# Two edits to a two-layer sequence kernel: the last token mixing in two halves, and the first mixing's keys by one product of an input that ScalarE and VectorE prepare

**Trace summary.** The page is one execution under the profiler, slowest core; times in us unless marked ns, Lnnn a source line. Parts: engine busy times, 40 slices in busy tenths (PEclk is TensorE's granted clock), DMA queues, the critical chain, the costliest instruction groups (busy, mean ns, idle before and its releaser), DMA issues.

```text
span 696.9 us, 16520 instructions
## 1 busy us (share of the span) xinstructions
PE 584.6 (84%) x6300; PEld 396.2 (57%) x6300; DVE 492.9 (71%) x1377; ACT 395.6 (57%) x716; POOL 265.5 (38%) x385
## 2 busy tenths in 40 slices
PE   1889984454498899999999786899999999999994
PEld 1667763353354454554544375778886666666663
DVE  6998957676666777677642477798875778888762
ACT  4598875620277868778688763135446344444342
POOL 7254575212153352551440141356564223333112
PEclk9999997585589999999999957999999999999996
DMA  8501122001031231230330000000000000000001
GB/s 311 132 2 33 33 93 122 1 1 44 25 70 43 30 70 28 44 71 17 56 66 6 3 1 0 1 0 1 1 1 1 1 1 16 16 16 15 16 16 31
DMA packets 35994, 25.04 MB, mean 36 GB/s; under 512 B 22298, under 2 KB 33116, under 8 KB 35532
## 3 DMA queue, kind: packets, MB, share of 16 engines
q1 hardware_dynamic: 31236, 19.24, 10.4%
q0 software_dynamic: 4032, 4.16, 3.0%
q10 hardware_dynamic: 648, 0.59, 0.3%
HBM read 10.32 MB, written 2.10 MB: 18 GB/s over the span
## 4 chain that ended last, share of the span: by engine, by line
PE 50%; issue 15%; DVE 12%; ACT 9%; POOL 8%; POOLq 3%; DVEq 2%; DMA 1%; ACTq 0%
PE ps L895 4%; POOL shared L456 4%; PE ps L1147 4%; PE ps L1152 4%; ACT shared L1243 3%; PE ps L944 3%; PE ps L1079 3%; ACT z L400 3%; PE ps L1160 2%; PE ps L1163 2%; PE ps L1120 2%; PE ps L1137 2%; PE ps L1138 2%; PE ps L874 2%; POOLq L384 2%
## 5 line engine op out<-in xcount | busy, mean ns | idle before, releaser
L1319 ACT ACTIVATE shared<-ps 128x1024 f32<-128x1024 f32 x144 | 144.7, 1024 | 49.2 <-PE ps L874 48.5
L400 ACT ACTIVATE z<-x_tile,shift,rstd 128x128 f32<-128x128 f32 (+1 forms) x160 | 65.4, 484 | 53.3 <-POOL shift L385 49.2
L895 PE MATMUL ps<-shared 128*32 128x512 f32 (+7 forms) x1024 | 78.7, 415 | 6.8 <-DVE shared L1714 6.6
L381 POOL TENSOR_TENSOR rstd<-arg,minus_half 128x4 f32<-128x4 f32 (+1 forms) x40 | 46.6, 1165 | 92.0 <-DVE arg L369 66.7
L456 POOL DMA_DIRECT2D shared<-shared x84 | 48.5, 585 | 52.8 <-PE ps L874 46.7
L874 PE MATMUL ps<-shared 36*64 36x448 bf16 (+7 forms) x1024 | 57.1, 288 | 0.0
L542 POOL TENSOR_TENSOR shared<-shared 128x512 f32<-128x512 f32 x32 | 35.5, 1109 | 40.6 <-ACT shared L1234 40.6
L643 POOL TENSOR_TENSOR shared<-shared,minus_half 128x4 f32<-128x4 f32 x16 | 16.3, 1018 | 89.2 <-DVE shared L1908 89.2
L895 PEld LDWEIGHTS ps<-shared 128*32 128x32 f32 x1024 | 25.4, 109 | 41.6 <-issue 32.0
L1243 ACT ACTIVATE shared<-shared 128x128 f32<-128x128 f32 x128 | 44.3, 495 | 0.0
L1369 ACT ACTIVATE shared<-x_tile,shared 128x128 f32<-128x128 f32 x64 | 26.3, 482 | 30.8 <-POOL shared L645 30.8
(11 more groups left out here) (216 smaller groups left out, 1457.6 us busy)
## 6 DMA issues: line engine op xcount, KB each, us to landing
shared<-shared SPq DMA_DIRECT2D x96, 48.0 KB
shared<-shared POOLq DMA_DIRECT2D x84, 48.0 KB, 3.4
shared<-in_x_blocks SPq DMA_DIRECT2D x4, 512.0 KB, 6.9
x_tile<-in_x SPq DMA_DIRECT2D x1, 2048.0 KB, 10.9
shared<-shared SPq DMA_DIRECT2D x16, 128.0 KB, 2.6
shared<-in_zeros SPq DMA_DIRECT2D x2, 1024.0 KB, 5.5
out_x<-x_tile SPq DMA_DIRECT2D x8, 256.0 KB, 2.3
late<-in_dft_f SPq DMA_DIRECT2D x1, 768.0 KB, 4.6
```

The costliest lines, as they stand in the source:

```text
L381: ins = e.tensor_tensor(rstd[q][:, 0:k, :], arg[q][:, 0:k, :], minus_half[:, 0:k * NT].rearrange("p (k i) -> p k i", k=k), ALU.pow)
L400: ins = e.activation(z[q][:, i, :], x_tile[:, tile(seq(stage, b), i)], ACT.Identity, bias=shift[q][:, i:i + 1], scale=rstd[q][:, 0, i:i + 1])
L895: ins = e.matmul(bank(4)[32 * i:32 * i + 32, KB * j:T], v_pair[q][:, j, 4 * g + i, :], pr_, start=(j == 0), stop=(j == 4))
L1319: e.activation(dst, src, ACT.Exp, scale=SCALE).then_inc(s("p_ready"), 1)
```

**Old kernel.**

| what | value |
|---|---|
| median of 3 runs | 699.66 us |
| profiled execution's own time | 699.08 us |
| its span in the profile | 696.9 us |
| TensorE busy | 584.6 us, 84% of the span |
| VectorE busy | 492.9 us, 71% |
| ScalarE busy | 395.6 us, 57% |
| GpSimd busy | 265.5 us, 38% |
| 490 to 510 us: TensorE, VectorE, ScalarE, GpSimd busy of 20.00 us | 20.00, 15.69, 10.36, 13.35 us |
| 670 to 697 us: TensorE, VectorE, ScalarE, GpSimd busy of 27.00 us | 15.58, 10.38, 7.04, 4.83 us |
| granted TensorE clock, 490 to 510 and 670 to 697 us | 1.00 and 0.79 of full speed |

**Reference program.**

```python
x = x + toeplitz(layernorm(x), t)          # update 3, "toep"
x = x + mixing(layernorm(x), W_r, W_k, W_v, mu_r, mu_k)   # first mixing
x = x + scan(layernorm(x), ...)            # gates, states by a scan over time, output product
x = x + mixing(layernorm(x), ...)          # second mixing

def mixing(x, W_r, W_k, W_v, mu_r, mu_k):
    x_prev = concatenate([zeros, x[:, :-1, :]], axis=1)
    xr = mu_r * x + (1.0 - mu_r) * x_prev
    xk = mu_k * x + (1.0 - mu_k) * x_prev
    r = sigmoid(einsum('btc,dc->btd', xr, W_r))
    k = einsum('btc,dc->btd', xk, W_k)
    k_act = square(relu(k))
    return r * einsum('btc,dc->btd', k_act, W_v)
```

**Change tried.** It does two things. (1) For the first mixing, ScalarE writes a second copy of the transposed sequence, multiplied by mu_k (mix_k), VectorE adds the earlier token times (1 - mu_k) in one instruction (key_inputs), and TensorE multiplies W_k once. The rates keep their two products. (2) The second mixing of the last sequence is done in two halves of 256 tokens, each with its own semaphores and banks, from the scan's output product on; the engines finish mixing 14 first. The last addition to x is on VectorE in place of GpSimd, and the last store is two stores of half the size.

```diff
         w_r2 = part([2, C])
-        w_k2 = part([2, C])
+        mix_k = [part([T]) for q in range(2)]
+        one_minus = part([1])
...
-            for b in range(B):
+            for b in range(B - 1):
                 e.wait_ge(s("mixed"), B + b + 1)
                 e.dma_start(od[:, b * NT:(b + 1) * NT, :],
                             x_tile[:, b * T:(b + 1) * T].rearrange("p (n c) -> p n c", c=C)).then_inc(s("out_stored"), 16)
-            e.wait_ge(s("out_stored"), 16 * B)
+            for h in range(2):
+                e.wait_ge(s("half_mixed"), h + 1)
+                some = slice((B - 1) * NT + 2 * h, (B - 1) * NT + 2 * h + 2)
+                e.dma_start(od[:, some, :], x_tile[:, C * some.start:C * some.stop].rearrange("p (n c) -> p n c", c=C)).then_inc(s("out_stored"), 16)
+            e.wait_ge(s("out_stored"), 16 * (B + 1))
...
+                    def half_rstd(h):
+                        two = slice(2 * h, 2 * h + 2)
+                        e.wait_ge(s("half_var"), h + 1)
+                        if h == 0:
+                            e.wait_ge(s("mix_z"), MIXES - 1)
+                        e.tensor_tensor(rstd_m[:, two], arg_m[:, two], minus_half[:, 0:2], ALU.pow)
+                        e.drain()
+                        e.tensor_tensor(shift_m[:, two], minus_mean_m[:, two], rstd_m[:, two], ALU.mult).then_inc(s("half_rstd"), 1)
...
+                    half_rstd(0)
+                    half_rstd(1)
+                    mix_add(MIXES - 2, 0)
...
                     def keys(k, q):
                         if k >= 1:
                             e.wait_ge(s("mix_gated"), k)
-                        if k < PRODUCTS:
-                            e.wait_ge(s("mix_front"), k + 1)
-                            e.matmul(bank(2), w_k2[:, 0, :], zT[q][:, 1:1 + T], start=True, stop=False)
-                            e.matmul(bank(2), w_k2[:, 1, :], zT[q][:, 0:T], start=False, stop=True).then_inc(s("mix_k"), 1)
-                        else:
-                            e.wait_ge(s("mix_xk"), k + 1 - PRODUCTS)
-                            e.matmul(bank(2), w_k[:, :], xkT[q][:, :], start=True, stop=True).then_inc(s("mix_k"), 1)
+                        e.wait_ge(s("mix_xk"), k + 1)
+                        e.matmul(bank(2), w_k[:, :], xkT[q][:, :], start=True, stop=True).then_inc(s("mix_k"), 1)
...
+                            rows = bank(1 if b == B - 1 and i >= 2 else 7)[:, C * i:C * i + C]
                             for j in range(MI):
-                                e.matmul(bank(7)[:, C * i:C * i + C], uT[q][:, j, P * i:P * i + P], w_od[:, j, :],
+                                e.matmul(rows, uT[q][:, j, P * i:P * i + P], w_od[:, j, :],
                                          start=(j == 0), stop=False)
                             for j in range(MI):
-                                ins = e.matmul(bank(7)[:, C * i:C * i + C], chT[q][:, j, P * i:P * i + P], w_out[:, j, :],
+                                ins = e.matmul(rows, chT[q][:, j, P * i:P * i + P], w_out[:, j, :],
                                                start=False, stop=(j == MI - 1))
+                            if b == B - 1 and i == 1:
+                                ins.then_inc(s("o_half"), 1)
+                        if b == B - 1:
+                            ins.then_inc(s("o_half"), 1)
+                            return
                         ins.then_inc(s("o_bank"), 1)
...
+                    def half_turn(h):
+                        e.wait_ge(s("half_z"), h + 1)
+                        if h == 0:
+                            e.wait_ge(s("mix_front"), MIXES - 1)
+                        else:
+                            e.wait_ge(s("half_var"), 2)
+                        for i in range(2 * h, 2 * h + 2):
+                            ins = e.transpose(bank((6, 7)[h])[:, P * i:P * i + P], zm[:, i, :], ident[:, :])
+                        ins.then_inc(s("half_turned"), 1)
+
+                    def half_keys(h):
+                        lo, hi = T // 2 * h, T // 2 * (h + 1)
+                        e.wait_ge(s("half_xk"), h + 1)
+                        e.wait_ge(s("u_ready"), MI * B)
+                        e.matmul(bank((0, 1)[h])[:, lo:hi], w_k[:, :], xkT[1][:, lo:hi], start=True, stop=True).then_inc(s("half_k"), 1)
+
+                    def half_rates(h):
+                        e.wait_ge(s("half_xr"), h + 1)
+                        if h == 0:
+                            e.wait_ge(s("mix_rsig"), MIXES - 1)
+                        for i in range(2 * h, 2 * h + 2):
+                            ins = e.matmul(bank((3, 5)[h])[:, C * i:C * i + C], xmT[1][:, P * i:P * i + P], w_r[:, :], start=True, stop=True)
+                        ins.then_inc(s("half_r"), 1)
+
+                    def half_values(h):
+                        e.wait_ge(s("half_kact"), h + 1)
+                        if h == 0:
+                            e.wait_ge(s("mix_gated"), MIXES - 1)
+                        for i in range(2 * h, 2 * h + 2):
+                            ins = e.matmul(bank((2, 4)[h])[:, C * i:C * i + C], kact[1][:, P * i:P * i + P], w_v[:, :], start=True, stop=True)
+                        ins.then_inc(s("half_v"), 1)
...
+                    values(MIXES - 2, 0)
+                    half_turn(0)
+                    half_turn(1)
+                    half_keys(0)
+                    half_rates(0)
+                    half_keys(1)
+                    half_rates(1)
+                    half_values(0)
+                    half_values(1)
...
+                        if k < PRODUCTS:
+                            if k >= 2:
+                                e.wait_ge(s("mix_xk"), k - 1)
+                            e.copy(zT[q][:, 1:1 + T], bank(6))
+                            e.activation(mix_k[q][:, :], bank(6), ACT.Copy, scale=mus[:, 1:2]).then_inc(s("mix_front"), 1)
+                        else:
+                            e.copy(zT[q][:, 1:1 + T], bank(6)).then_inc(s("mix_front"), 1)
...
+                    def half_norm(h):
+                        e.wait_ge(s("half_rstd"), h + 1)
+                        if h == 0:
+                            e.wait_ge(s("mix_turned"), MIXES - 1)
+                        for i in range(2 * h, 2 * h + 2):
+                            ins = e.activation(zm[:, i, :], x_tile[:, tile(B - 1, i)], ACT.Identity, bias=shift_m[:, i:i + 1],
+                                               scale=rstd_m[:, i:i + 1])
+                        ins.then_inc(s("half_z"), 1)
+
+                    def half_front(h):
+                        e.wait_ge(s("half_turned"), h + 1)
+                        if h == 0:
+                            e.wait_ge(s("mix_r"), MIXES - 2)
+                        lo, hi = T // 2 * h, T // 2 * (h + 1)
+                        e.copy(zT[1][:, 1 + lo:1 + hi], bank((6, 7)[h])[:, lo:hi]).then_inc(s("half_front"), 1)
+
+                    def half_keys(h):
+                        lo, hi = T // 2 * h, T // 2 * (h + 1)
+                        e.wait_ge(s("half_k"), h + 1)
+                        if h == 0:
+                            e.wait_ge(s("mix_v"), MIXES - 2)
+                        e.activation(kact[1][:, lo:hi], bank((0, 1)[h])[:, lo:hi], ACT.Relu)
+                        e.drain()
+                        e.square(kact[1][:, lo:hi], kact[1][:, lo:hi]).then_inc(s("half_kact"), 1)
+
+                    def half_rates(h):
+                        lo, hi = T // 2 * h, T // 2 * (h + 1)
+                        e.wait_ge(s("half_r"), h + 1)
+                        if h == 0:
+                            e.wait_ge(s("mix_gated"), MIXES - 2)
+                        e.activation(rsig[1][:, lo:hi], bank((3, 5)[h])[:, lo:hi], ACT.Sigmoid).then_inc(s("half_rsig"), 1)
...
+                    half_norm(0)
+                    half_norm(1)
+                    half_front(0)
+                    half_front(1)
+                    half_keys(0)
+                    half_rates(0)
+                    half_keys(1)
+                    half_rates(1)
...
-                e.tensor_scalar(w_k2[:, 0, :], w_k[:, :], mus[:, 1:2], None, ALU.mult)
-                e.drain()
-                e.tensor_tensor(w_r2[:, 1, :], w_r[:, :], w_r2[:, 0, :], ALU.subtract)
-                e.tensor_tensor(w_k2[:, 1, :], w_k[:, :], w_k2[:, 0, :], ALU.subtract).then_inc(s("scan_weights"), 1)
+                e.tensor_scalar(one_minus[:, :], mus[:, 1:2], -1.0, 1.0, ALU.mult, ALU.add)
+                e.drain()
+                e.tensor_tensor(w_r2[:, 1, :], w_r[:, :], w_r2[:, 0, :], ALU.subtract).then_inc(s("scan_weights"), 1)
...
+                    def key_inputs(k, q):
+                        e.wait_ge(s("mix_front"), k + 1)
+                        if k >= 2:
+                            e.wait_ge(s("mix_k"), k - 1)
+                        e.scalar_tensor_tensor(xkT[q][:, :], zT[q][:, 0:T], one_minus[:, :], mix_k[q][:, :], ALU.mult, ALU.add) \
```

(82 more changed lines are left out.)

**Predicted.** TensorE was taken to bound the rounds, and one serial chain through all engines the end. The rounds' 4 us plus the end's 5 us made 9 us, giving 690.7 us, range 687.5 to 694.5.

**After the run.** Run time went down by 1.2%.

The changed kernel takes 691.92 us, the median of 4 runs (689.61 to 693.56), against 699.92 us before (4 runs, 699.37 to 701.04): a ratio of 0.9881, 95% interval 0.9846 to 0.9917. The profiled execution took 689.61 us, its span is 687.8 us. That is the fastest of the four, so the span is 9.1 us shorter, while the medians differ by 8.0 us.

What follows compares the result with a forecast made beforehand.

Steps and rivals of the forecast that it cites:

- 4 us from the rounds: Rounds 1 to 8: 5.2 us from six rounds, less 0.7 us in round 7 and 0.5 us in round 1.
- The end in halves: Last sequence's second mixing: engines wait half a unit only; last addition ends near 689.2 instead of 694.22 us, 5 us saved.
- the start of its normalising: Last mixing: normalising starts near 679.6 us instead of 680.85 us, when ScalarE is done with mixing 14.
- the slow clock of the old end: Last mixing: keys and rates assumed at the slow rate seen there, 2.04 us for the 512-column product.
- 7 us for that case: At the end: if shorter idle keeps the clock up, the halves save 7 us instead of 5 us.
- TensorE bounds the rounds, and each gives 0.86 us: Dropping the second key product saves 0.86 us in each of rounds 1 to 5 and 8, 5.2 us together.
- 0.4 us of slack left to VectorE: Per round: idle of 1.33 and 0.64 us, less the 0.7 us pass and 0.86 us shorter round, leaves 0.4 us.
- VectorE is late at the start: Round 1: VectorE is late there, so another 0.5 us is taken off the rounds' gain.
- Round 6: Gives nothing: its keys start right behind the gate and would now wait for VectorE's new pass instead.
- Round 7: Loses 0.7 us: its chain runs through VectorE to the first gate product, with the new pass ahead of it.

Runs made afterwards that it cites:

- second profile of the changed kernel: The changed kernel run again unaltered, on the same chip as the other follow-up kernels: 694.0 us (4 runs, 692.33 to 696.39), ratio 0.9914.

**Why the prediction was right, and where it was off.**

The forecast was 690.7 us, 9 us less than before: 4 us from the rounds and 5 us at the end. Measured were 691.92 us, 8.0 us less (ratio 0.9881). The main cause of the outcome is the overlap of the two halves of the last sequence at the end: with the halves alone the kernel took 695.38 us against 700.87 us (ratio 0.9916), and in the changed kernel the stretch from the last output product to the end of the span went from 23.77 to 18.15 us. The keys by one product, alone, gave 698.86 against 700.87 us (0.9973), less than their 4 us.

- The end in halves: 5 us forecast, 5.62 us measured in the trace. The forecast followed the last mixing engine by engine and put the start of its normalising 6.5 us after the start of the last output product; it was 6.41 us. It put the end of the last addition at 16.1 us; it was 15.89 us. The store after it took 0.42 us less, which was not in the sum. It kept the slow clock of the old end for keys and rates: that held for three of the four groups of products (1.22, 1.06 and 1.06 us); the last rates (0.89 us) and the values were faster. What the clock gives is about 1 us either way: with the halves alone, in an execution with the clock full to the end, the stretch to the last addition took 14.90 us, 6.2 us less than before, where the forecast had 7 us for that case. With the end left whole and the last addition moved to VectorE, at nearly the clock of the changed kernel, it took 19.38 us. So of the 5.2 us from 21.09 to 15.89 us, 3.49 us are the overlap of the halves, 0.55 us the last addition on another engine, and 1.16 us a clock that was higher in one execution than in the other. Here the addition takes 0.69 us on VectorE and 1.09 to 1.26 us on GpSimd. The Trainium skill, "GPSIMD Engine Reference", section 4.1, tells to keep such additions on VectorE, GpSimd being about twice slower at two inputs, and the trace agrees in direction at 1.6 to 1.8 times.
- TensorE bounds the rounds, and each gives 0.86 us: right for rounds 1, 4, 5 and 8 in the first profile of the changed kernel (0.85 to 0.86 us each). For round 1 it depends on the execution. Of the six profiles with one key product in round 1, three had the granted clock fall there: the sixteen products of its inverse took 5.41 us instead of 3.72, and the round 11.78 us, only 0.06 us less than the 11.84 us before. The forecast counted 0.4 us of slack left to VectorE after a pass of 0.7 us. The pass took 0.78 us from its start to the next instruction's, yet the slack was there: VectorE's own work between two rounds took 10.36 us (from 486.77 to 497.13 us) while TensorE's took 10.89, so TensorE stayed the bound.
- VectorE is late at the start, 0.5 us taken off: mis-sized. Round 2 gained 0.01 us and round 3 0.53 us, a loss of 1.2 us. VectorE had been building the scan's decay rows for 2.0 us, and the keys of round 2 waited 0.56 us for its pass. The slack had been read from round 4, where no such work stands.
- Round 6, where the keys wait for VectorE in either form, gives nothing: 0.14 us. Right.
- Round 7, where the chain runs through VectorE, loses 0.7 us for the pass: the pass cost 0.67 us there, but two terms were missing. TensorE's transposes started 0.34 us later, behind ScalarE, so the round lost 1.01 us at the full clock. And TensorE waits 2.07 us there for VectorE, where it had waited 0.60 us: in three of the four profiles with this wait the granted clock then fell to half, the two gate products took up to 1.88 and 1.91 us instead of 1.12 and 1.02, and the round lost 2.7 us (15.7 against 13.02 us). The forecast thought of the clock only at the end. With two key products put back in rounds 6 and 7 the wait was 0.61 us, the clock stayed full, the round took 13.13 us, and the kernel took 690.38 us, 3.6 us less than the changed kernel on the same chip (694.0 us; ratios 0.9851 and 0.9914, whose intervals end at 0.9874 and begin at 0.9882). With the wait filled by two products whose result is discarded the clock stayed full too and the round took 14.03 us.
- So rounds 1 to 8 gave 3.1 us in the profile without a fall of the clock, not 4. With a fall in round 7 alone, as the kernel with only the new keys shows it, rounds 1 to 7 gave 0.6 us (81.02 against 81.61 us) and round 8 0.9 us. With falls in rounds 1 and 7, in the second profile of the changed kernel, rounds 1 to 7 lost 0.3 us (81.93 us). That the total came within 1.2 us of the forecast is in part luck, as errors offset each other: the end gave 0.6 us more, and in the profile 0.39 us came ahead of the rounds, where the change does almost nothing.

The Trainium skill, "TensorE: Matmul & The Clock Gate", section "HAM oscillation — how this bites in real kernels", describes a kernel whose products start at half rate after each of its waits for a transfer. The traces here agree in part: after the wait of round 7, which is for VectorE, the half rate followed in three of four profiles and cost 1.7 us on top of the 1.0 us that the round had lost at the full clock.

**What to carry to other kernels.**

A pass moved from a saturated engine to one with slack pays only in the rounds where that slack exists: count it round by round, first and last rounds too, and leave the old form where the other engine is on the path. A serial end is worth splitting when each engine idles most of it; make the split from the last shared producer on. A wait of TensorE should be priced with the clock it may lose afterwards, and a kernel with such waits should be judged by several executions.

**What the runs showed of the hardware that was not expected.**

The same program had the granted clock fall or not after the same wait. After the wait of 2.07 us it fell in three of four profiles; with 0.60 or 0.61 us, or with 0.36 us behind filling products, in none of four profiles. After the wait of 1.89 or 1.90 us in round 1, three of five profiles ran the next sixteen products in 5.41 us and two in 3.72 us. In all five the sixteen products before that wait, themselves behind a wait of 1.80 or 1.81 us, had run in 3.72 us. In the other three profiles, the kernel before among them, these earlier products took 5.41 us, behind waits of 1.84 to 1.88 us; there the wait of round 1 was only 0.20 us and nothing was lost, as the next products waited for VectorE either way. So the same fall costs 0.8 us or nothing by where it lands. In the first profile of the changed kernel, its fastest execution, no fall happened in these places. What decides it in a given execution was not found.
